# Front and loads reordered, and the transposed scores masked by a GpSimd select after the exponential

## The diff under test

The mask products of `a_scores_t` are gone. Instead `a_keep_causal` sets the masked exponentials in `pT` to zero with GpSimd's `affine_select`, 128 columns at a time or two times 128, and `a_values` waits for the selects. The masks of `a_scores` stay. The first pair's maxima now take the direct way: a wide turn, a copy into `mW`, and products of ones with `mW` in place of the DMAs. The order table is new throughout, and GpSimd's splitting of the maxima and its selects are in it. The front puts GpSimd's decay terms ahead of its picks, in two halves, makes each pick copy for both pairs at once, and moves one step of the angle ahead of VectorE's `ln_scale`. Small loads go from the SyncE queue to the ScalarE queue, the `rope` tables load early, and the weights of the second layer in another order. Some filler products are added.

```diff
-DIRECT_PIECES = ()
+DIRECT_PIECES = (0,)
...
-S_WIDE, ST_NARROW = 28, 34
-S_WARM = (2, 2, 2, 2, 2, 2, 1, 1, 1)
+S_WIDE, ST_NARROW = 24, 34
+S_WARM = (2,) * 9
...
-            sp.dma_start(angle_in[:, 0:3], d["angle"][:, TOK:TOK + 3]).then_inc(angle_loaded, 16)
-            sp.dma_start(angle_in[:, 3:5], d["angle"][:, 0:2]).then_inc(angle_loaded, 16)
...
-            sp.dma_start(dec_in[:], d["decay"][:, TOK:TOK + 5]).then_inc(dec_loaded, 16)
...
             load_attention(0)
+            sp.dma_start(rope[:], d["rope"]).then_inc(rope_in, 16)
+            sp.dma_start(qkscale[:], d["qkscale"]).then_inc(rope_in, 16)
...
+            decay_coefficients()
+            by_pair = ident.rearrange("p (b n) -> p n b", n=PAIRS)[:, 0:PICKED]
             for side, p3, slots in ((0, 0, slice(0, 3)), (0, 1, slice(3, 5)), (0, 2, slice(5, 6)),
                                     (1, 0, slice(0, 4, 3)), (1, 0, slice(5, 6)), (1, 1, slice(1, 5, 3)), (1, 2, slice(2, 3))):
-                for pair in range(PICKED):
...
-                    pool.tensor_copy(into, source).then_inc(picks_made, 1)
-                if side == 0 and p3 == 2:
-                    decay_coefficients()
+                into = pick[:, side, p3].rearrange("p n (b z) -> p n b z", z=SLOTS)[:, :, :, slots]
+                source = by_pair.unsqueeze(3).broadcast_to([P, PICKED, P // SLOTS, into.shape[3]])
+                pool.tensor_copy(into, source).then_inc(picks_made, 1)
+                if side == 1 and slots == slice(0, 4, 3):
+                    decay_parts()
...
+            def a_keep_causal(m):
+
+                u, par = divmod(m, 2)
+                g, n = divmod(u, len(ST_UNITS))
+                odd, _ = ST_UNITS[n]
+                if odd is None:
+                    own = pT[:, g % 2, par:GROUP:2, 1024:1024 + P]
+                elif n % 2:
+                    own = pT[:, g % 2, 2 * odd + par, TOK:PT_COLS].rearrange("p (n c) -> p n c", n=2)[:, :, 0:P]
+                else:
+                    own = pT[:, g % 2, 2 * odd + par:2 * odd + par + 1, 0:P]
+                pool.wait_ge(a_exp, m + 1)
+                pool.affine_select(own, own, pattern=[[0, 1 if odd is not None and n % 2 == 0 else 2], [1, P]],
+                                   compare_op=ALU.is_ge, fill=0.0, base=0, channel_multiplier=-1).then_inc(a_causal, 1)
...
+            act.dma_start(angle_in[:, 0:3], d["angle"][:, TOK:TOK + 3]).then_inc(angle_loaded, 16)
+            act.dma_start(angle_in[:, 3:5], d["angle"][:, 0:2]).then_inc(angle_loaded, 16)
+            act.dma_start(dec_in[:], d["decay"][:, TOK:TOK + 5]).then_inc(dec_loaded, 16)
...
+            dve.wait_ge(steps, 4)
+            dve.scalar_tensor_tensor(rem, turns, -(TWO_PI - two_pi_hi), rem, ALU.mult, ALU.add).then_inc(steps, 1)
             ln_scale(LN_ATT, xn)
             dve.wait_ge(dec_steps, 1)
             dve.reciprocal(dec[:, 3:4], dec[:, 2:3]).then_inc(gate_steps, 1)
-            dve.wait_ge(steps, 4)
-            dve.scalar_tensor_tensor(rem, turns, -(TWO_PI - two_pi_hi), rem, ALU.mult, ALU.add).then_inc(steps, 1)
...
-                for k, (pair, j, off) in enumerate(parts):
-                    for h in range(2):
-                        for par, rows in enumerate((rows_of(0), rows_of(1))):
-                            own = off + WIN * h
-                            last = pe.matmul(banks[par][:, own:own + WIN], causal[rows, h, 0, :], ident_b[rows, rows],
+                            last = pe.matmul(banks[par][:, off:off + TOK - P * j], ones_b[rows], mW[rows, P * j:TOK],
                                              start=False, stop=True, skip_group_check=True)
...
-                pe.wait_ge(a_exp, 2 * len(ST_UNITS) * g + EXP_BEFORE[j])
+                pe.wait_ge(a_causal, 2 * len(ST_UNITS) * g + EXP_BEFORE[j])
```

More of the change, by code:

```diff
@@ L105 @@
 ATT = {
[L106 to L120, removed]
@@ L121 @@
-    "normalize": (2684, 3798, 3985, 4402)}
+    "scores": (104, 176, 267, 393, 515, 642, 777, 858, 1029, 1112, 1232, 1367, 1488, 1677, 1813, 1975, 2110, 2218,
+      2368, 2512, 2664, 2859),
+    "turn_max": (610, 949, 1583, 2265, 2709, 3173),
+    "scores_t": (729, 981, 1314, 1432, 1615, 1948, 2065, 2191, 2334, 2484, 2637, 2755, 2905, 3023, 3141, 3303, 3441,
+      3594, 3621, 3649),
+    "values": (1713, 1858, 2011, 2136, 2538, 2783, 2932, 2965, 3206, 3330, 3406, 3469, 3804, 3916, 3992, 4026),
@@ new lines @@
+    "out": (2404, 3524, 3677, 4167),
+    "copy_max": (653, 993, 1626, 2316, 2787, 3273),
+    "exp": (799, 850, 1052, 1102, 1364, 1414, 1483, 1533, 1685, 1735, 1997, 2047, 2116, 2166, 2266, 2366, 2416, 2466,
+      2535, 2585, 2687, 2737, 2837, 2887, 2955, 3005, 3073, 3174, 3223, 3323, 3373, 3423, 3492, 3542, 3648, 3698,
+      3748, 3798, 3848, 3898),
+    "copy_out": (2216, 3123, 3599, 4099),
+    "maxima": (151, 185, 242, 309, 376, 437, 498, 532, 581, 648, 715, 776, 837, 898, 959, 1026, 1093, 1154, 1215,
+      1282, 1349, 1410, 1471, 1532, 1593, 1660, 1734, 1795, 1878, 1945, 2031, 2092, 2156, 2190, 2284, 2350, 2424,
+      2485, 2559, 2593, 2730, 2797, 2916, 2977),
@@ L124, in core_steps @@
+    "normalize": (2627, 3598, 3751, 4240),
+    "keep": (937, 966, 1114, 1164, 1426, 1571, 1600, 1641, 1748, 1798, 2254, 2283, 2312, 2353, 2394, 2428, 2478,
+      2600, 2682, 2723, 2764, 2799, 2899, 2949, 3067, 3161, 3190, 3235, 3285, 3385, 3435, 3485, 3554, 3604, 3710,
+      3760, 3810, 3860, 3910, 3960),
+    "parts": (509, 533, 557, 580, 849, 872, 896, 919, 1482, 1506, 1530, 1553, 2165, 2189, 2212, 2236, 2558, 2582,
+      2641, 2665, 3049, 3096, 3120, 3143)}
 def core_steps(*names):
@@ L355, in build @@
         a_exp = sem("a_exp")
+        a_causal = sem("a_causal")
         a_pv = sem("a_pv")
@@ L406, in build @@
         N_FRONT, N_MATS, N_MASKS, N_LAYER = 16, 16, 48, 16 * (3 + 6 * LAYERS)
-        N_PICKS = 5 + 7 * PICKED + 2 * PICKED
+        N_PICKS = 5 + 7 + 2 * PICKED
         N_FILLS = 9
@@ L562, in _ @@
                 if i == 1:
+                    load_mlp(1)
+                if i == 2:
                     load_attention(1)
[L564 to L568, removed]
             for j, (_, half) in enumerate(JOBS):
@@ L623, in decay_coefficients, with decay_parts @@
                 pool.tensor_tensor(dec[:, 9:10], dec[:, 0:1], dec_in[:, 2:3], ALU.mult).then_inc(dec_steps, 1)
+            def decay_parts():
                 pool.wait_ge(gate_steps, 3)
@@ L634, in decay_coefficients @@
                     pool.tensor_tensor(left, src, prod_m, ALU.add).then_inc(dec_steps, 1)
+            decay_coefficients()
+            by_pair = ident.rearrange("p (b n) -> p n b", n=PAIRS)[:, 0:PICKED]
             for side, p3, slots in ((0, 0, slice(0, 3)), (0, 1, slice(3, 5)), (0, 2, slice(5, 6)),
                                     (1, 0, slice(0, 4, 3)), (1, 0, slice(5, 6)), (1, 1, slice(1, 5, 3)), (1, 2, slice(2, 3))):
-                for pair in range(PICKED):
-                    into = pick[:, side, p3, pair, :].rearrange("p (b z) -> p b z", z=SLOTS)[:, :, slots]
-                    source = ident[:, pair:P:PAIRS].unsqueeze(2).broadcast_to([P, P // SLOTS, into.shape[2]])
-                    pool.tensor_copy(into, source).then_inc(picks_made, 1)
-                if side == 0 and p3 == 2:
-                    decay_coefficients()
+                into = pick[:, side, p3].rearrange("p n (b z) -> p n b z", z=SLOTS)[:, :, :, slots]
[3 more added lines that the diff above has]
+                    decay_parts()
             for side, slot, top in ((0, EXTRA_K, DEC_ROWS // 2), (1, EXTRA_Q, 0)):
@@ L667, in a_max_parts @@
                     pool.tensor_tensor(max_part(i, 2), rem, max_part(i, 1), ALU.subtract).then_inc(a_maxparts, 1)
-            for i in range(len(MAX_PIECES)):
-                for step in range(4):
-                    a_max_parts(i, step)
+            def a_keep_causal(m):
[11 more added lines that the diff above has]
+                                   compare_op=ALU.is_ge, fill=0.0, base=0, channel_multiplier=-1).then_inc(a_causal, 1)
+            for what, n in core_steps("parts", "keep"):
+                if what == "parts":
+                    a_max_parts(n // 4, n % 4)
+                if what == "keep":
+                    a_keep_causal(n)
             pool.wait_ge(rope_in, 32)
@@ L721, in _ @@
             act.activation(gate[:, 0:1], angle_in[:, 0:1], ACT.Exp, scale=-1.0).then_inc(gate_exp, 1)
+            act.wait_ge(dec_loaded, 16)
+            act.activation(dec[:, 0:2], dec_in[:, 0:2], ACT.Exp, scale=-1.0).then_inc(gate_exp, 1)
             ln_square(LN_ATT)
@@ L724, in _ @@
             ln_rsqrt(LN_ATT)
-            act.wait_ge(dec_loaded, 16)
-            act.activation(dec[:, 0:2], dec_in[:, 0:2], ACT.Exp, scale=-1.0).then_inc(gate_exp, 1)
             act.wait_ge(angle_steps, 6)
@@ L1138, in _ @@
             last.then_inc(a_proj, 1)
-            keep_warm(2)
+            keep_warm(3)
             pe.wait_ge(picks_made, N_PICKS)
@@ L1160, in _ @@
             pick_decay(0, 1)
```

(28 more changed lines are left out.)

## The computation

```python
def _L0_attn_ref(x, Wqkv, Wo, log_xi, pi_gate_logit, e_gate_logit):
    ...
    theta = pos[:, None] * pi_inv_freq[None, :]
    theta = theta[None, :, :] * pi_g[:, None, None]
    cos, sin = (jnp.cos(theta), jnp.sin(theta))
    q_rot = _rotate(q, cos, sin)
    k_rot = _rotate(k, cos, sin)
    scores = jnp.einsum('bhqd,bhkd->bhqk', q_rot, k_rot) / jnp.float32(math.sqrt(dh))
    xi = jnp.exp(log_xi)
    d_mat = jnp.abs(i[:, None] - i[None, :])
    decay_bias = -(d_mat[None, :, :] / xi[:, None, None]) * e_g[:, None, None]
    scores = scores + decay_bias[None]
    causal = jnp.tril(jnp.ones((n, n), dtype=bool))
    scores = jnp.where(causal[None, None], scores, jnp.float32(-jnp.inf))
    attn = jax.nn.softmax(scores, axis=-1)
    out = jnp.einsum('bhqk,bhkd->bhqd', attn, v)
    ...
x = x + _L0_attn_ref(_layernorm(x), ...)
x = x + _L0_ffn_ref(_layernorm(x), ...)
```

## Baseline

| What | Value |
|---|---|
| Time, median of 3 | 184.49 us |
| The profiled execution | 185.08 us; span of the slowest core 183.0 us |
| Spans of the eight cores | 180.6 to 183.0 us |
| Mean granted clock, by core | 0.981 on the slowest, 0.991 on six, 1.0 on the fastest |
| Busy over the span | PE 167.7, DVE 125.8, ACT 117.4, POOL 55.9 us |

### Its profile

One profiled execution on the slowest core, in us unless ns is written; L12 is line 12 of the kernel. 1 busy time (PEld: TensorE's weight loads), 2 busy tenths in 40 slices (PEclk: granted clock), 3 DMA queues, 4 the chain that ended last, 5 costly groups with the idle time before them and its releaser, 6 DMA issues.

```text
span 183.0 us, 4358 instructions; the slowest of 8 cores (180.6 to 183.0 us)
## 1 busy us (share of the span) xinstructions
PE 167.7 (92%) x1694; PEld 114.0 (62%) x1694; DVE 125.8 (69%) x273; ACT 117.4 (64%) x226; POOL 55.9 (31%) x111
## 2 busy tenths in 40 slices
PE   7894999888999989998999999999997998999994
PEld 7553676552554558567566677656774585767882
DVE  6749769996771212399899687898577995885042
ACT  2338641581889945465766579866996568795363
POOL 8999002110117700077016800048200275000000
PEclk9999699996999999999999999999999999999999
DMA  3682466064040000004000030000310000301000
GB/s 83 176 175 85 128 176 177 20 215 150 1 121 1 5 0 4 0 0 116 4 0 0 4 87 5 0 0 2 78 42 4 0 0 0 91 0 36 0 0 29
DMA packets 7908, 9.21 MB, mean 50 GB/s; under 512 B 1590, under 2 KB 6224, under 8 KB 7888
## 3 DMA queue, kind: packets, MB, share of 16 engines
q1 hardware_dynamic: 7888, 8.94, 18.5%
HBM read 4.99 MB, written 0.26 MB: 29 GB/s over the span
## 4 chain that ended last, share of the span: by engine, by line
PE 56%; DVE 17%; ACT 16%; POOL 7%; issue 3%; ACTq 0%; POOLq 0%
PE ps L1105 8%; PE ps L1418 7%; PE ps L1122 6%; DVE negm L985 6%; PE ps L1290 5%; PE ps L1352 4%; PE ps L1374 4%; PE ps L1398 3%; PE ps L1197 2%; PE ps L1462 2%; PE ps L1147 2%; PE ps L1264 2%; PE ps L1404 2%; PE ps L1428 2%; DVE pT L1070 1%
## 5 line engine op out<-in xcount | busy, mean ns | idle before, releaser
L691 POOL TENSOR_TENSOR pT<-pT 128x512 f32<-128x512 f32 x16 | 20.3, 1272 | 62.0 <-DVE pT L1070 57.3
L1122 PE MATMUL ps<-mean_w 128*128 128x128 f32 x182 | 27.9, 297 | 1.3 <-POOL mean_w L589 1.0
L1122 PEld LDWEIGHTS ps<-mean_w 128*128 128x128 f32 x182 | 25.6, 207 | 5.0 <-issue 2.5
L985 DVE TENSOR_REDUCE negm<-ps 128x1 f32<-128x384 f32 (+3 forms) x56 | 23.9, 493 | 3.0 <-PE ps L1203 2.8
L794 ACT ACTIVATE pT<-ps 128x512 f32<-128x512 f32 x40 | 21.5, 597 | 6.7 <-PE ps L1274 6.3
L1105 PE MATMUL ps<-mats,pT 128*128 128x128 f32 x160 | 25.2, 281 | 0.3 <-DVE pT L1022 0.2
L1105 PEld LDWEIGHTS ps<-mats,pT 128*128 128x128 f32 x160 | 17.6, 141 | 9.3 <-ACT pT L884 2.6
L1418 PE MATMUL ps<-wqkv,hT 128*128 128x512 f32 x32 | 17.1, 620 | 1.5 <-ACT hT L826 1.0
L857 ACT ACTIVATE pT<-ps 128x512 f32<-128x512 f32 x16 | 9.6, 598 | 7.0 <-PE ps L1418 6.9
L1058 DVE TENSOR_REDUCE ss<-pT 128x8 f32<-128x512 f32 x16 | 10.9, 679 | 3.8 <-ACT pT L857 3.8
L1352 PEld LDWEIGHTS ps<-v_cross,pT 128*64 128x64 f32 x128 | 8.6, 137 | 7.2 <-ACT pT L889 4.7
(11 more groups left out here) (165 smaller groups left out, 333.9 us busy)
## 6 DMA issues: line engine op xcount, KB each, us to landing
v_cross<-v_own SPq DMA_DIRECT2D x6, 260.0 KB, 3.5
wqkv<-in_wqkv SPq DMA_DIRECT2D x2, 512.0 KB
qP<-part SPq DMA_DIRECT2D x6, 128.0 KB
kP<-part SPq DMA_DIRECT2D x6, 128.0 KB
w<-in_w SPq DMA_DIRECT2D x2, 341.0 KB
wqkv<-in_wqkv SPq DMA_DIRECT2D x2, 256.0 KB
wo<-in_wo SPq DMA_DIRECT2D x2, 256.0 KB
rope<-in_rope SPq DMA_DIRECT2D x1, 512.0 KB, 3.6
```

The costliest lines, as they stand in the source:

```text
L691: pool.tensor_tensor(r[:, u, :], t1[:, u % 2, :], t2[:, u % 2, :], ALU.add).then_inc(f_rope, 1)
L985: dve.tensor_reduce(negm[:, t, par, pair:pair + 1], bank[:, off:off + P * (t + 1)], AX.X, ALU.max, negate=True).then_inc(a_max, 1)
L1122: pe.matmul(ps[:, bank, 0:P], mean_w[:], mean_w[:], start=True, stop=True)
```

## Timing with the edit

Run time went down by 0.77%.

The changed kernel takes 183.78 us (median of 20 runs, 182.68 to 184.56) against 185.12 us (20 runs, 183.75 to 186.8) for the kernel before. The ratio is 0.9923, with a 95% interval of 0.9904 to 0.9941: about 0.8% faster, under half of what was forecast.

A forecast was written before the change was run, and what follows sets the result against it. It took small steps to bound the first attention until about 25 us, VectorE's row maxima from 33.2 to 42.0, then TensorE to 55.6; 0.8 + 2.6 - 0.5 = 2.9 us off gave 181.6 us, range 179.4 to 184.0.

The forecast's parts named there:

- 0.8 in the front: First attention's front, a chain of small steps until about 25 us: GpSimd's list ends sooner by cheaper, joined copies, 0.8 us off.
- 2.6 for the mask products: Attention core: 128 mask products are 3.4 us of TensorE, some 2.6 us in the TensorE-bound part after 42 us; 2.6 off.
- 0.5 for the last select: Attention core, GpSimd's new selects: only the last one adds latency, about 0.5 us given back.
- as foreseen: First pair in the core: maxima without a DMA let its exponentials begin earlier, moving a little TensorE work into VectorE-bound time.
- reckoned to come out even: Attention core: the first pair's extra products cost about what its earlier exponentials gain.
- some 20 forecast: GpSimd in the core: forty selects of 128 or 256 columns estimated at 20 us, on an engine nearly idle there.
- the danger named: GpSimd's layer tables behind the selects hold up VectorE if 256-column selects exceed 1 us: some 5 us back, 186.5 us.
- The clock as a danger: TensorE's clock, 0.77 from 42.0 to 49.5 us, may sink once more with less work; no size given.

## Review

### Why the prediction was right in direction and wrong in mechanism

The forecast was 181.6 us, 2.9 us below the 184.49 of before: 0.8 in the front, 2.6 for the mask products, less 0.5 for the last select. Measured were 1.34 us less, from 185.12 to 183.78: the right direction and under half the size. The gain comes from something that was not in the sum, so it is luck that the time lies in the stated range of 179.4 to 184.0.

In what follows, the attention core is the work of the first attention from its first score product to the turn that ends it; filler products are products whose results nobody reads, put in to keep TensorE busy; the picks are the products in front of the core that pack two pairs of heads.

**The main cause is the clock of TensorE.** Before, the granted clock fell to 0.50, the lower of its two levels of 1.2 and 2.4 GHz, by the mean clocks once on 92 and twice on 33 of 152 cores (19 executions of eight), and each fall cost about 1.15 us (median spans 180.45, 181.6 and 182.8 us). After, it fell once on 28 of 160. The time is that of the slowest of eight cores: its median span goes from 182.8 to 182.0 us. On cores whose clock held, the median span is 180.45 us before and 180.6 after: no gain is left. The other 0.5 of the 1.34 us lie outside these spans: 0.26 are the difference between two groups of executions of the kernel before (185.12 and 184.86 us, the spans being those of the second), and some 0.3 were not traced. The early fall, in windows of core 0 of the kernel before:

```profile
15.00:16.00 1.00, 0.23 (x3) 0.04 (x1) 0.93 (x3) 0.81 (x4) 0.92 (x7) 1.00 0.21 70
16.00:17.00 1.00, 0.00 (x0) 0.00 (x0) 1.00 (x1) 0.54 (x2) 1.00 (x6) 1.00 0.00 0
...
18.00:18.50 0.50, 0.50 (x3) 0.14 (x3) 0.50 (x2) 0.50 (x1) 0.16 (x2) 0.73 0.15 41
18.50:19.00 0.50, 0.50 (x3) 0.22 (x2) 0.50 (x2) 0.50 (x1) 0.00 (x0) 0.50 0.09 25
```

TensorE is idle ahead of the first pick, for 1.99 to 3.02 us over the eight cores, and just after it starts again the clock column (after the busy times of PE, PEld, DVE, ACT and POOL) goes from 1.00 to 0.50; seven cores show this. In the change the idle time is 0.83 to 1.76 us, and none does. Filling that time in the kernel before with 16 filler products, and nothing else, kept the clock there on all profiled cores and gave a ratio of 0.9954 to the kernel before; the whole change gave 0.9923. With the seven filler products that the change adds between the picks taken out again, six of eight cores still kept the clock there, so the earlier steps do most of this. The other part of the gain comes with the changed core, told below under the clock as a danger. The Trainium skill, page "TensorE: Matmul & The Clock Gate", Part 1: The HAM clock gate, says that a block gates the array's clock by how busy TensorE has lately been, and passes half the pulses after idling; the trace agrees, with 0.50 after the idle stretch.

**The mask products: the step that failed.** They were priced at 2.6 us of 3.4 in all (128 at 0.21 us for eight), since TensorE was busy 7.50 of 7.50 us from 42.0 to 49.5 and 5.91 of 6.10 after that, while VectorE had slack. Left out of the kernel before, with nothing in their place, they shorten the attention core by 0.64 us on cores whose clock held there, from 42.14 to 41.50. The window had been read on a core whose clock was at 0.77 there, and VectorE was busy for 4.92 us of it. At a clock of 1.00 VectorE is busy 6.37 us, and TensorE nearly throughout, with the products (first line, core 1 of the kernel before) and without them (second line, core 0):

```profile
42.00:49.50 7.50, 7.29 (x128) 3.82 (x129) 6.37 (x16) 5.06 (x10) 1.04 (x5) 1.00 0.30 92
42.00:49.50 7.50, 7.21 (x102) 3.02 (x98) 6.38 (x17) 5.45 (x11) 1.35 (x7) 1.00 0.31 95
```

So a nearly full TensorE did not show that it set the pace. The whole core on such cores, cut at the last maximum, tells more. Of the kernel before, windows of core 1:

```profile
24.49:54.31 29.82, 27.39 (x423) 16.66 (x422) 26.76 (x63) 17.39 (x34) 4.15 (x20) 1.00 0.41 120
54.31:66.63 12.32, 11.47 (x170) 5.82 (x166) 1.65 (x6) 9.82 (x20) 6.87 (x16) 1.00 0.01 2
```

Without the mask products, core 0:

```profile
24.11:53.57 29.46, 26.41 (x345) 14.51 (x346) 26.75 (x63) 17.18 (x35) 4.15 (x20) 1.00 0.43 122
53.57:65.61 12.04, 10.73 (x122) 4.61 (x119) 1.65 (x7) 9.62 (x19) 6.87 (x16) 1.00 0.01 2
```

Of the changed kernel, core 0:

```profile
22.71:53.15 30.44, 27.76 (x369) 16.67 (x368) 26.77 (x63) 17.74 (x35) 12.29 (x44) 1.00 0.39 111
53.15:65.39 12.24, 10.22 (x108) 4.48 (x107) 1.65 (x6) 9.19 (x19) 9.18 (x26) 1.00 0.01 2
```

Up to the last maximum VectorE is busy 26.76 of 29.82 us before, so about 3 us were all that anything else could free there, and the same 26.75 stand in 29.46 us without the products. After it TensorE is busy 0.74 us less without the products, but the stretch gives up only 0.28. Over both parts its busy time falls by 38.86 - 37.14 = 1.72 us, half of those 3.4 us. In the change TensorE is busy 1.25 us less after the last maximum (11.47 to 10.22), and 0.08 us are gained: it waits instead, for selects. These rows fit a TensorE that shares the pace with VectorE, with the exponentials and with the chain of the last maxima; which wait took each part of the rest was not followed.

**The new order.** The first exponential starts earlier, at 30.45 us against 32.97 on cores that kept their clock, as foreseen, but the maxima end at 53.15 against 53.06. Up to the last maximum the attention core takes 30.44 instead of 29.82 us on the cores above, and 30.35 on a core of the changed kernel without its selects. At a full clock the whole comes, on one core each, to 42.14 us before, 41.50 with the mask products left out, 41.92 with the new order and the first pair's direct products but no mask, and 42.58 with the selects too. So the new order with the direct products, reckoned to come out even, costs some 0.4 us. The two were not told apart as its cause.

**The front's 0.8 us.** The steps do end sooner: without the seven added fillers the first score product starts at 21.60 to 22.32 us where the clock holds, against 23.07 on the core of before that held it. With them it starts at 22.70 to 23.14. At an equal clock that leaves at most 0.4 us of the front's gain. The seven fillers had been passed over in the sum.

**The selects.** Their price was about right: forty took 14.0 us against some 20 forecast, at 0.29 us for 128 columns and 0.41 for 256, on an engine with room. Leaving them out of the changed kernel shortens the end of the core by 0.66 us, against 0.5 forecast. The layer tables behind them, the danger named, ended about 1 us after VectorE was ready for them on core 0, yet VectorE still waited 1.42 us for ScalarE afterwards, so they cost nothing.

**The clock as a danger.** The forecast saw the 0.77 of the core, and feared that less work on TensorE would lower the clock once more. With the mask products alone left out that happened: four of eight profiled cores, those without an early fall, fell in the core instead, and a fifth fell in both places. In the change it went the other way: with the changed core behind the old front no core of 32 had two falls, against 33 of 152, and the ratio to the kernel before was 0.9956, though the attention core itself was no shorter (42.55 to 42.74 us against 42.14). Which part of the new core keeps the clock up (its order, the direct products, or three more fillers) was not separated, so the cause of this part of the gain stays open.

### What to carry to other kernels

Before pricing a change, list the granted clock of every core and compare cores of equal clock: here the one core in eight that kept its clock showed beforehand that about 1 us per fall was to be had, and afterwards that the rest of the change came to nothing. That an engine is busy throughout a window does not show that it bounds the stage: TensorE was busy 7.29 of 7.50 us with the suspected work and 7.21 without it. Leaving that work out is the cheap test. Filler products in TensorE's idle time gave 0.46% here, while the seven between awaited products took back most of what the front had gained, about 0.8 to 1.1 us: put them where the engine would be idle.

### What was not expected of the hardware

The same program on the same inputs loses TensorE's clock on some cores and not on others: before, the one profiled core that held it through the front had idled 2.07 us, while another that had idled 1.99 us lost it. So the length of the idle time alone does not decide it; what does was not shown.

A sum of two SBUF tiles on VectorE changed length with what GpSimd did beside it. On core 0 of the kernel before, in the timeline:

```profile
15.31 1.30 POOL L641 CAST pick<-mats 128x32 bf16<-128x32 f32 x8
...
15.79 1.32 DVE L947 TENSOR_TENSOR pT<-pT 128x512 f32<-128x512 f32 x1
```

On core 0 of the kernel after:

```profile
13.84 0.69 DVE L973 TENSOR_TENSOR pT<-pT 128x512 f32<-128x512 f32 x1
14.06 0.52 POOL L637 TENSOR_TENSOR dec<-dec_b,dec_in 96x1 f32<-96x1 bf16 x1
```

The sum takes 1.32 us beside a run of GpSimd's copies, and 0.69 after the change, when it is GpSimd's one-column product that takes 0.52 instead of 0.19. The Trainium skill, page "SBUF — State Buffer", section "SBUF: two separate sides", says that VectorE with two SBUF inputs and GpSimd share a pair of ports, which one of them holds for a whole instruction while the other waits; the trace agrees as far as it goes, since in each pair one of the two takes longer.
